# Flamingo block on one core: masks fetched as a turn begins, the second norm's transposes a turn later, query and key halves made by GpSimd, the experts inside both branch bodies

**Profiler page.** The page is one execution under the profiler, slowest core; times in us unless marked ns, Lnnn a source line. Parts: engine busy times, 40 slices in busy tenths (PEclk is TensorE's granted clock), DMA queues, the critical chain, the costliest instruction groups (busy, mean ns, idle before and its releaser), DMA issues.

```text
span 580.6 us, 8248 instructions
## 1 busy us (share of the span) xinstructions
PE 481.0 (83%) x2908; PEld 326.8 (56%) x2908; DVE 407.6 (70%) x694; ACT 324.3 (56%) x481; POOL 155.4 (27%) x245
## 2 busy tenths in 40 slices
PE   4497997499299299299479998568999999999996
PEld 2254664266166156156246655346787777777784
DVE  5499686187087178268348775049899999999997
ACT  2335565166166156256346666155677777777773
POOL 7210030510430350250160405055042233224200
PEclk9569899599699689789879998788999999999999
DMA  8791433133132222321402200500412422342211
GB/s 258 195 242 51 119 91 109 28 91 92 45 109 77 61 74 74 99 55 38 117 18 70 60 1 2 151 1 1 149 72 91 160 113 90 115 157 91 90 74 72
DMA packets 34475, 52.40 MB, mean 90 GB/s; under 512 B 9104, under 2 KB 20768, under 8 KB 32704
## 3 DMA queue, kind: packets, MB, share of 16 engines
q1 hardware_dynamic: 33040, 51.04, 28.7%
q10 hardware_dynamic: 1392, 0.80, 0.6%
HBM read 41.20 MB, written 11.40 MB: 91 GB/s over the span
## 4 chain that ended last, share of the span: by engine, by line
PE 67%; DVE 13%; POOL 7%; issue 5%; DMA 3%; ACT 2%; SPq 2%; ACTq 0%; DVEq 0%; POOLq 0%
PE banks L1019 13%; PE banks L1033 12%; PE banks L1132 12%; PE banks L1004 9%; PE banks L1119 4%; PE banks L1120 4%; PE banks L1121 4%; DVE maxes L676 3%; DVE k_pad L853 3%; POOL xn L415 2%; DMA maskq_u<-in_maskq 2%; DVE probs L849 2%; PE banks L944 1%; SPq L224 1%; PE banks L937 1%
## 5 line engine op out<-in xcount | busy, mean ns | idle before, releaser
L676 DVE TENSOR_REDUCE maxes<-banks 128x1 f32<-128x512 f32 x256 | 166.9, 685 | 108.6 <-PE banks L1004 108.5
L504 ACT ACTIVATE probs<-banks 128x512 f32<-128x512 f32 x256 | 143.7, 598 | 80.9 <-PE banks L1019 79.8
L1019 PE MATMUL banks<-q_shift,k_pad 128*128 128x256 f32 x512 | 124.0, 327 | 0.2 <-DVE q_shift L700 0.2
L1019 PEld LDWEIGHTS banks<-q_shift,k_pad 128*128 128x128 f32 x512 | 87.7, 198 | 44.8 <-ACT probs L504 28.8
L1004 PE MATMUL banks<-k_pad,q_stack 128*128 128x512 f32 x256 | 108.1, 435 | 1.9 <-DVE all_kept L801 1.9
L1132 PE MATMUL banks<-k_pad,w_hi 128*128 128x512 f32 x256 | 93.9, 409 | 1.8 <-DVE k_pad L853 1.3
L1033 PE MATMUL banks<-probs,v_one 128*32 128x256 f32 x1024 | 86.9, 410 | 4.9 <-issue 4.9
L849 DVE TENSOR_TENSOR probs<-probs,v_one 128x1024 f32<-128x1024 f32 x64 | 81.3, 1272 | 10.5 <-ACT probs L583 3.3
L853 DVE TENSOR_TENSOR k_pad<-probs,k_pad 128x1024 fp32r<-128x1024 f32 x61 | 86.7, 1421 | 1.4 <-ACT k_pad L589 0.7
L589 ACT ACTIVATE k_pad<-probs 128x1024 fp32r<-128x1024 f32 x64 | 68.0, 1063 | 29.0 <-PE banks L1132 21.9
L583 ACT ACTIVATE probs<-banks,b 128x1024 f32<-128x1024 f32 x64 | 71.5, 1119 | 17.0 <-PE banks L1121 17.0
(11 more groups left out here) (120 smaller groups left out, 483.3 us busy)
## 6 DMA issues: line engine op xcount, KB each, us to landing
v_one<-expert_weights SPq DMA_DIRECT2D x12, 1024.0 KB, 4.5
k_pad<-k_rows SPq DMA_DIRECT2D x128, 64.0 KB, 1.9
k_rows<-k_hi SPq DMA_DIRECT2D x16, 256.0 KB, 3.1
q_stack<-q_rows SPq DMA_DIRECT2D x32, 128.0 KB, 2.8
w_raw<-in_experts SPq DMA_DIRECT2D x16, 256.0 KB, 4.7
v_one<-expert_weights SPq DMA_DIRECT2D x8, 512.0 KB, 4.9
ctx_t<-in_ctx_t SPq DMA_DIRECT2D x8, 256.0 KB, 2.7
k_rows<-k_lo SPq DMA_DIRECT2D x8, 256.0 KB, 3.0
```

Source lines behind the costliest of these rows:

```text
L504: act.activation(probs[:, kt:kt + 2, i, :], st[u % 3].rearrange("p (k q) -> p k q", k=2), ACT.Exp, scale=SCALE).then_inc(exp_done, 1)
L676: dve.tensor_reduce(maxes[:, b % 2, qt, g, i:i + 1], sc[n % 3], AX_X, ALU.max).then_inc(max_done, 1)
L1019: last = pe.matmul(st[u % 3][:, s * NQ:(s + 1) * NQ], k_pad[u // 8 % KBUFS][:, i, (kt + s) * P:(kt + s + 1) * P], q_shift[:, u // 16 % 2, ...
```

**Timings so far.**

- median of 3 runs: 584.27 us (583.96 to 586.5)
- the profiled execution's own time: 582.76 us
- its span: 580.6 us
- mean granted TensorE clock: 0.898 of full speed
- TensorE busy: 481.0 us (83%)
- VectorE busy: 407.6 us (70%)
- ScalarE busy: 324.3 us (56%)
- GpSimd busy: 155.4 us (27%)

**Task.**

```python
attn = softmax(where(mask, q @ k.T / sqrt(8), -inf))           # 16 heads, q from layernorm(x), k and v from ctx
x = x + tanh(g_xattn) * ((attn @ v) @ Wo.T + bo)
h = layernorm(x)
c = top4_normalised(softmax(h @ router_w + router_b))          # 2048 tokens x 16 experts
out = sum_e c[:, e] * (gelu(h @ w1[e] + b1[e]) @ w2[e] + b2[e])
x = x + tanh(g_ffn) * out
```

**Modification.**

- The fetch of both masks of batch b+2 is issued as turn b begins, ahead of the key loads, and no longer after the queries have gone to scratch.
- The second norm's transposes of batch b-1 (unit 25 of turn b) and its router logits (unit 27) go a turn on, to units 1 and 3; those of batch 6 stay in the last turn, at units 26 and 28. A list ORDER of the tasks on bank 7 replaces TURN.
- ScalarE copies q and k with their bias from PSUM to SBUF (`q_out`, `k_out`); GpSimd makes both halves of each from there. VectorE no longer makes their low halves.
- GpSimd's list of a turn is in another order.
- The expert part of TensorE's program stands in both bodies of the branch on the mask, and no longer behind it. Its first eight units stand in another order among the last attention tasks; ScalarE and VectorE follow it. GpSimd makes the low half of one of the first units (number 3), and not of three.

```diff
-POOLS = 4
+POOL_UNIT = 3
...
+        q_all, k_all = sb("q_all", [P, NQ]), sb("k_all", [P, NK])
...
-        TURN = [("heads_t0", -1), ("heads_t1", -1), ("attn_t", -1), ("max_t", 1), ("wo", -1), ("k", 2), ("v", 1),
-                ("xn_t", 2), ("q", 2), ("x1_t", -1), ("logits", -1), ("max_t", 2)]
+        ORDER = []
+        for n in range(B):
+            if n >= 2:
+                ORDER += [("x1_t", n - 2), ("logits", n - 2)]
+            if n:
+                ORDER += [("heads_t0", n - 1), ("heads_t1", n - 1), ("attn_t", n - 1)]
+            ORDER.append(("max_t", 2 * n + 1))
+            if n:
+                ORDER.append(("wo", n - 1))
+            if n + 2 < B:
+                ORDER.append(("k", n + 2))
+            if n + 1 < B:
+                ORDER.append(("v", n + 1))
+            if n + 2 < B:
+                ORDER += [("xn_t", n + 2), ("q", n + 2)]
+            if n + 1 < B:
+                ORDER.append(("max_t", 2 * n + 2))
+        ORDER += [(name, B - 2) for name in ("x1_t", "logits")]
+        ORDER += [(name, B - 1) for name in ("heads_t0", "attn_t", "x1_t")]
...
             for b in range(B - 1):
+                if b + 2 < B:
+                    mask_q(b + 2)
+                    mask_t(b + 2)
                 pad_keys(G * (b + 1) + 1)
                 if b + 3 < B:
                     context(b + 3)
@@ -308,8 +328,6 @@
                 pad_keys(G * (b + 1) + 3)
                 if b + 2 < B:
                     queries_to_scratch(b + 2)
-                    mask_q(b + 2)
-                    mask_t(b + 2)
                     pad_keys(G * (b + 2))
                     stack_queries(b + 2)
...
+            def k_halves(b):
+                pool.wait_ge(k_ok, b - 1)
+                pool.wait_ge(st_k, 48 * b)
+                pool.tensor_copy(k_hi[:, :], k_all[:, :]).then_inc(khi_ok, 1)
+                pool.wait_ge(khi_ok, b + 1)
+                pool.tensor_tensor(k_lo[:, :], k_all[:, :], k_hi[:, :].bitcast(F32), ALU.subtract).then_inc(klo_ok, 1)
+
+            def q_halves(b):
+                pool.wait_ge(q_ok, b - 1)
+                pool.wait_ge(st_q, 48 * b)
+                pool.tensor_copy(q_hi[:, :], q_all[:, :]).then_inc(qhi_ok, 1)
+                pool.wait_ge(qhi_ok, b + 1)
+                pool.tensor_tensor(q_lo[:, :], q_all[:, :], q_hi[:, :].bitcast(F32), ALU.subtract).then_inc(qlo_ok, 1)
...
             for b in range(B):
                 if b:
                     x_plus_bo(b - 1)
+                if b + 2 < B:
+                    ln_x(b + 2)
+                if b >= 2:
+                    h_halves(b - 2)
                 if b + 1 < B:
                     bias_t(b + 1)
                 if b + 2 < B:
-                    ln_x(b + 2)
                     bias_q(b + 2)
+                if 2 <= b < 2 + EARLY_E:
+                    weight_halves(b - 2)
+                if b + 2 < B:
+                    k_halves(b + 2)
                 if b:
                     ln_x1(b - 1)
-                    h_halves(b - 1)
-                if 2 <= b < 2 + EARLY_E:
-                    weight_halves(b - 2)
+                if b + 2 < B:
+                    q_halves(b + 2)
+            h_halves(B - 2)
             x_plus_bo(B - 1)
             ln_x1(B - 1)
             h_halves(B - 1)
-            pool.wait_ge(g_lo_ok, 1)
-            for v in range(1, POOLS):
-                pool.wait_ge(g_hi_ok, v + 1)
-                pool.tensor_tensor(g_lo[:, v % 2, :], gw[v % 2], g_hi[:, v % 2, :].bitcast(F32), ALU.subtract).then_inc(g_lo_ok, 1)
+            v = POOL_UNIT
+            pool.wait_ge(g_lo_ok, v)
+            pool.wait_ge(g_hi_ok, v + 1)
+            pool.tensor_tensor(g_lo[:, v % 2, :], gw[v % 2], g_hi[:, v % 2, :].bitcast(F32), ALU.subtract).then_inc(g_lo_ok, 1)
             for e in range(EARLY_E, NEXP):
                 weight_halves(e)
...
+            def q_out(b):
+                act.wait_ge(q_full, b + 1)
+                act.wait_ge(qlo_ok, b)
+                act.activation(q_all[:, :], bank_of("q", b)[:, 0:NQ], ACT.Identity, bias=cols[:, 0:1]).then_inc(q_ok, 1)
+
+            def k_out(b):
+                act.wait_ge(k_full, b + 1)
+                act.wait_ge(klo_ok, b)
+                act.activation(k_all[:, :], bank_of("k", b), ACT.Identity, bias=cols[:, 1:2]).then_inc(k_ok, 1)
...
+                    if b >= 2 and j == 1:
+                        x1_t_copy(b - 2)
+                    if b and j == 11:
+                        attn_t_copy(b - 1)
+                    if b == B - 1 and j == 27:
+                        x1_t_copy(b - 1)
                     if b + 2 < B:
                         if j == 17:
-                            k_hi_half(b + 2)
+                            k_out(b + 2)
                         if j == 21:
                             xn_t_copy(b + 2)
                         if j == 23:
-                            q_hi_half(b + 2)
+                            q_out(b + 2)
...
             heads_copy(B * G - 1)
-            attn_t_copy(B - 1)
             act.wait_ge(ld_c, 64)
             first_gelu(0)
+            attn_t_copy(B - 1)
             first_gelu(1)
-            x1_t_copy(B - 1)
             hi_half(0)
             first_gelu(2)
             hi_half(1)
+            first_gelu(3)
+            x1_t_copy(B - 1)
+            hi_half(2)
             router_exp(1)
-            first_gelu(3)
             for v in range(4, len(FIRST)):
-                hi_half(v - 2)
                 first_gelu(v)
-            hi_half(len(FIRST) - 2)
+                hi_half(v - 1)
...
-                    if j == 30 and b + 1 < B:
+                    if j == 29 and b + 1 < B:
                         shift(2 * b + 2)
                     if b:
                         if j == 7:
@@ -826,20 +876,17 @@
                             residual(b - 1)
                         if 16 <= j <= 19:
                             x1_statistics(b - 1, j - 16)
-                        if j == 27:
-                            logits_out(b - 1)
-                    elif j == 16:
+                    if b >= 2 and j == 3:
+                        logits_out(b - 2)
+                    if b == 0 and j == 16:
                         dve.wait_ge(ld_x, 16)
                         x_statistics(slice(2 * QT, TT), 4 * QT + 11)
-                    if b + 2 < B:
-                        if j == 18:
-                            k_lo_half(b + 2)
-                        if j == 24:
-                            q_lo_half(b + 2)
                     if b == B - 1 and j == 19:
                         router(0)
                     if b == B - 1 and j == 28:
-                        weights_out(0, [banks[:, 0, :], banks[:, 1, :]])
+                        logits_out(b - 1)
+                    if b == B - 1 and j == 30:
+                        weights_out(0, [banks[:, 2, :], banks[:, 7, :]])
...
             normalise(B - 1, 0)
             normalise(B - 1, 1)
+            first_weigh(0)
             residual(B - 1)
             for step in range(4):
                 x1_statistics(B - 1, step)
-            first_weigh(0)
+            lo_half(0)
             first_weigh(1)
+            first_weigh(2)
+            lo_half(1)
+            first_weigh(3)
             logits_out(B - 1)
-            router(1, lambda: (lo_half(0), first_weigh(2)), lambda: first_weigh(3))
-            first_weigh(POOLS)
+            router(1, lambda: lo_half(2), lambda: first_weigh(4))
             weights_out(1, acc[2:4])
-            dve.wait_ge(g_lo_ok, POOLS)
-            lo_half(POOLS)
-            first_weigh(POOLS + 1)
-            for v in range(POOLS + 2, len(FIRST)):
+            dve.wait_ge(g_lo_ok, POOL_UNIT + 1)
+            for v in range(5, len(FIRST)):
                 first_weigh(v)
                 lo_half(v - 1)
             for v in range(len(FIRST), NEXP * UNITS_E):
...
-                return {"attn_t": attnt_ok, "max_t": qshift_ok, "wo": x1_ok, "k": klo_ok, "v": v_ok, "xn_t": xnt_ok,
-                        "q": qlo_ok, "x1_t": x1t_ok, "logits": lg_ok}[task], b + 1
-
-            def exists(task, b):
-                if task == "max_t":
-                    return 1 <= b < HALVES
-                return {"k": 2, "q": 2, "xn_t": 2, "v": 1}.get(task, 0) <= b < B
+                return {"attn_t": attnt_ok, "max_t": qshift_ok, "wo": x1_ok, "k": k_ok, "v": v_ok, "xn_t": xnt_ok,
+                        "q": q_ok, "x1_t": x1t_ok, "logits": lg_ok}[task], b - 1 if task in ("k", "q") else b + 1
 
             def passing(task, b):
 
-                turn, at = next((n, k) for n in range(B) for k, (name, ahead) in enumerate(TURN)
-                                if name == task and b == (2 * n if task == "max_t" else n) + ahead)
-                for k in range(turn * len(TURN) + at - 1, -1, -1):
-                    name, ahead = TURN[k % len(TURN)]
-                    n = k // len(TURN)
-                    other = (2 * n if name == "max_t" else n) + ahead
```

(128 more changed lines are left out.)

**Outcome.** Faster: a run takes 11.9% less time than it did.

The changed kernel takes 515.06 us (514.28 to 515.84) against 584.33 us (583.96 to 586.5): ratio 0.8808, 95% interval 0.8781 to 0.8835, a gain of about 69 us where 79 were forecast. The profiled span fell from 580.6 to 513.5 us.

A forecast was written before the change was run, and what follows sets the result against it. TensorE was taken to set the pace in attention, busy 33.9 of 34 us between stalls. Gains of 64 (stalls), 8 (clock) and 7 (passage into the experts) sum to 79 us: 584 - 79 = 505 us, between 495 and 519.

The forecast's parts named there:

- The main cause: Second norm's transposes in attention: TensorE waits for GpSimd, held in order at a late mask's conversion; 64.1 us over the run.
- The change takes both ends of this wait away: Second norm's transposes: masks are fetched as the turn begins, and transposes come a turn after their norm; 64 us won.
- Count all 64 us as won: Second norm's transposes in attention: the whole TensorE wait for GpSimd, 64.1 us over the run, was counted as gain.
- The clock term: Attention stretches behind the stall: clock 0.96 against 1.00, about 1.4 us in each of six turns, 8 us to win.
- 7 us in the passage into the experts: Attention into experts: 7 of 11 us idle won back by experts inside the branch body and a hidden unit.
- The halves on GpSimd cost TensorE nothing: Attention turns: VectorE sheds the low halves to GpSimd, which has 26 us free in 34; no cost to TensorE.
- The rival: Attention: GpSimd's longer list delays key and query halves; TensorE waits 14 us in six turns, 589 us; chance of slower 0.02.

**Why the prediction was right, and where its sum was off.**

**The main cause was read rightly: GpSimd, in order, sat at a mask conversion while the second norm stood behind it, and TensorE waited for that norm.** The wait at the second norm's transposes was 64.1 us before and is 4.4 us after. The early mask fetch alone took the kernel before from 584.3 to 524.3 us, which is 60.0 of the 69.7 us that the ratio of the whole change gives (0.8973 and 0.8808). With the fetch early, GpSimd's norm delayed the transposes by only 0.4 us in all over the five turns that had stalled (a turn is one batch of attention, in 32 units), at their old place. Beside the kernel with the early fetch alone, the whole change has six turns that are 5.3 us shorter in all (198.3 against 203.6), a passage into the experts that is 5.3 us shorter (21.7 against 27.05), and experts behind it that take 2.9 us longer.

**"The change takes both ends of this wait away": true, but the ends aren't equal.** Moving the transposes a turn on, with the mask still late, won 30.1 us (ratio 0.9484). The two overlap: 60.0 and 30.1 sum to more than the whole, since a wait that is gone can't be hidden a second time.

**"Count all 64 us as won": 59.7 were.** The five long stalls went. The last two batches have no later turn to move into, and of their 5.8 us, 4.4 are still there. In the last one GpSimd's small steps of the reciprocal root take 1.06 to 1.15 us each while VectorE runs a product with two operands in SBUF, and 0.19 to 0.22 us without. Rows of the changed kernel, GpSimd's (POOL) and VectorE's (DVE):

```profile
312.62 1.11 POOL L428 TENSOR_TENSOR rstd<-rstd 128x2 f32<-128x2 f32 x1
313.80 0.19 POOL L422 TENSOR_TENSOR rstd<-rstd 128x2 f32<-128x2 f32 x1
```

```profile
312.45 1.23 DVE L900 TENSOR_TENSOR k_pad<-probs,k_pad 128x1024 fp32r<-128x1024 f32 x1
314.53 1.23 DVE L896 TENSOR_TENSOR probs<-probs,v_one 128x1024 f32<-128x1024 f32 x1 [0.85 <-ACT probs L633]
```

The Trainium skill, page "GPSIMD Engine Reference", section "Specifications", says that GpSimd's SBUF interfaces are shared with VectorE, and that VectorE's instructions with two SBUF inputs contend for them. The trace agrees: the slow step shown falls on the first of these products, and the quick one between the two.

Five steps were slowed, by an estimated 4.5 us together, and TensorE waited 3.4 us there; that the wait goes without the products is argued, no run took them away.

**The clock term, 8 us in six turns: the total came out, partly by luck, and new waits took half as much away.** Only five turns had a long stall; the sixth waited 0.4 us. The five gave back more than the 1.4 us that the sum took for a turn, 1.65 us each in the mean: TensorE's busy time in them fell from 172.2 to 164.0 us, 8.3 us in all, as their mean granted clock rose from between 0.85 and 0.89 to 1.00. A turn too many and a price too low cancelled. The Trainium skill, page "TensorE: Matmul & The Clock Gate", section "Part 1: The HAM clock gate", says that the clock is gated to half by default and that activity releases it. The trace agrees in the two levels: 0.50 behind a wait in the kernel with only the transposes moved, and 1.00 in the unbroken turns.

The five turns got 62.4 us shorter: 57.9 us of stalls and 8.3 of clock, less 3.7 us that TensorE now stands idle in them. That idle time is a wait that the prediction passed over, at the transposes of the maxima. About 0.5 us of it in each turn comes at unit 28: the change makes these transposes one unit earlier, where the maxima of unit 27 are only just made. About 0.3 us comes at unit 13, whose place did not change; the kernel with only the early mask fetch waits as long there. With the transposes of unit 28 back at unit 29 the kernel took 510.6 us by its ratio, and the five turns took 165.4 us, 2.2 less than with the change.

**"7 us in the passage into the experts": the term that missed most.** The passage (from the output projection in the last turn to the one after the attention) itself became 6.7 us shorter, of which 0.8 us belong to the late norm (1.9 us of wait before, 1.1 after). The part behind it became 3.2 us longer: 1.8 us up to TensorE's last product and 1.4 us behind it. So 3.5 us reached the end where the sum had put 7, and 5.8 more for the late norm's waits in the two stretches. With the experts behind the branch and everything else as changed, TensorE waited 3.3 us for instructions again and the passage was 4.8 us longer. Of these, 4.1 us were left at TensorE's last product and 2.8 at the end, by one trace of each. So the branch bodies are worth 2.8 us at the end, and the new order with the rest of the change 0.7.

The bodies give some of their gain back where the program ends. From TensorE's last product to the end of the span it is 5.6, 6.0 and 6.7 us in the three kernels traced with the experts in the bodies, and 4.2 us in each of the four with the experts behind the branch. The last products in the chain that ended last, in the changed kernel (span 513.5 us) and in the same kernel with the experts behind the branch (515.2 us):

```profile
504.87 3.09 PE banks L1166 x12
```

```profile
507.89 3.10 PE banks L1166 x12
```

With the bodies, TensorE's program still has the other body to pass there; that this is the cause is argued, since the profile shows no instruction of it.

TensorE is not the limit everywhere behind the passage: it waited 7.6 us for VectorE's low halves up to 372 us, and the chain of work that ended last lies on VectorE and its issue from 348 to 368 us:

```profile
364.71 0.40 DVE probs L896
365.11 0.94 issue
366.05 2.32 DVE k_pad L900
...
368.42 1.67 PE banks L1166 x6
```

The two low halves that went from GpSimd back to VectorE, about 1.2 us each, may be part of the 1.8 us; no run took them alone.

**"The halves on GpSimd cost TensorE nothing": right to about 1 us.** With them back on ScalarE and VectorE the profiled span was 2.8 us longer, though the time (ratio 0.8841) is not clear of the changed kernel's. The whole difference was there when the first output projection came: in the first turn VectorE's statistics delay the low half of k, and TensorE waits 4.6 us for it, against 2.1 us for row maxima in the changed kernel. The six later turns took 197.3 us with the halves back and 198.3 with the change.

**The rival, that GpSimd's longer list would starve TensorE of stacked operands, did not come about:** the turns after show no wait of TensorE for keys or queries, with GpSimd busy 15.7 of 33.6 us.

In sum (profiled spans): stalls in five turns 57.9, clock 8.3, less 3.7 of new idle time, what comes ahead of the stalled turns and the one turn without a long stall 1.1, passage and experts 3.5, together the measured 67.1 us. The 1.0 us ahead of the stalled turns is no more than two traces of the same program differ by there (85.6 and 86.6 us).

**What to carry to other kernels.**

An in-order list is as late as its latest input: when an engine waits for a small result, look at what stands ahead of it in its maker's list, and fetch that first; here three moved lines of fetch gave 60 of 70 us. Two cures of one wait are not added, and a gain is carried through to the engine that limits the next stage before it is counted. When tasks are moved by a unit, check when their inputs are made: one unit too early cost about 2 us over five turns.

**What the runs showed of the hardware.**

A shorter wait can cost more clock than a longer one. Behind an 11.4 us wait of the kernel before, TensorE's clock was down for 4.6 us at a mean of 0.69; behind the 4.60 us wait of the kernel with only the transposes moved it was at 0.50 for 9.60 us. The rows of before, then those of the kernel with only the transposes moved:

```profile
144.40:155.80 11.40, 0.06 (x1) 0.00 (x0) 1.31 (x3) 0.62 (x2) 5.07 (x15) 0.68 0.25 67
155.80:160.40 4.60, 4.57 (x30) 2.68 (x31) 1.56 (x3) 2.05 (x5) 2.82 (x4) 0.69 0.00 0
160.40:179.11 18.71, 18.71 (x157) 11.41 (x156) 16.05 (x35) 12.28 (x24) 4.79 (x9) 1.00 0.30 85
```

```profile
145.80:150.40 4.60, 0.04 (x2) 0.04 (x1) 0.90 (x2) 0.46 (x1) 3.75 (x13) 0.92 0.53 144
150.40:160.00 9.60, 9.60 (x47) 5.83 (x47) 3.65 (x6) 3.92 (x8) 7.38 (x12) 0.50 0.10 29
```

In the long wait the clock had fallen while TensorE still stood (0.68 over the wait); in the short one it fell at the end (0.92), and the work behind it met most of the slow time. What each cost beyond the wait is read from the same instructions in the changed kernel, which ran them at 1.00 from 138.64 us on: those that took 4.6 us behind the long wait took 3.3 there, and those that took 9.7 us behind the short wait took 5.4. The next instruction of each stretch in the changed kernel:

```profile
141.91 0.48 PE L1053 MATMUL banks<-q_shift,k_pad 128*128 128x256 f32 x2
...
144.07 0.50 PE L1053 MATMUL banks<-q_shift,k_pad 128*128 128x256 f32 x2
```

So the long wait lost 1.3 us of clock and the short one 4.3. Not every short wait cost so much: over five turns TensorE was busy 176.8 us with waits of 4.4 to 4.9 us, 172.2 us with waits of 11.4 to 11.9 us, and 164.0 us in the changed kernel, which is 12.9 and 8.3 us of clock.

A branch over a long body cost TensorE time. It waited 4.9 us for instructions in the passage of the kernel before and 3.3 us in the changed kernel with the experts behind the branch; with the experts in the bodies no such wait was left there, but the stretch from its last product to the end was 1.3 to 2.5 us longer than the 4.2 us of the kernels with the experts behind the branch.
